# Quantised feed-forward stage: layer norms in groups of three tiles, attention weights requested at its start, and matmuls into an unread bank in two gaps

## The edit

GpSimd sends the weight requests behind the last matmul of the feed-forward part (f2_ready) and subtracts once the first product of the quantised layer is there (hq_mm); the maxima follow in between. The two layer norms ahead of the layer run by groups of three tiles; so does the one behind it. The bias ln2b is added to H by GpSimd. Some copies and roundings move from DVE to ACT or are merged, the second product is accumulated in six banks with its inner index outermost, and TensorE issues 16 and 12 matmuls of 384 columns into a bank that nobody reads, ahead of the first and of the second product.

```diff
-            pool.wait_ge(S["q_range"], 2)
-            pool.partition_all_reduce(qs[:, 16:18], qs[:, 14:16], P, RMAX).then_inc(S["q_range_all"], 1)
-            pool.wait_ge(S["ham_ready"], 1)
-            pool.partition_all_reduce(qs[:, 31:32], qs[:, 30:31], P, RMAX).then_inc(S["ham_all"], 1)
-            pool.wait_ge(S["or_ready"], 1)
-            pool.partition_all_reduce(qs[:, 42:44], qs[:, 40:42], P, RMAX).then_inc(S["or_all"], 1)
+            pool.wait_ge(S["x_kept"], TT)
+            pool.wait_ge(S["ld_mamba"], 128)
+            pool.tensor_tensor(H[:, :, :], H[:, :, :], ln2b[:, :].unsqueeze(1).to_broadcast([P, TT, D]), ALU.add)\
+                .then_inc(S["h_biased"], 1)
...
+            pool.wait_ge(S["q_stats"], 5)
+            pool.partition_all_reduce(qs[:, 16:18], qs[:, 14:16], P, RMAX).then_inc(S["ranges_all"], 1)
             pool.wait_ge(S["ld_att"], 16 * 11)
             pool.wait_ge(S["att_lead"], 16 * 9)
+            pool.wait_ge(S["hq_mm"], 1)
             pool.tensor_tensor(VLO[:, :], v_full[:, :], VH[:, :], ALU.subtract).then_inc(S["att_rest"], 1)
             pool.tensor_tensor(VBL[:, :], v_both[:, :], VBH[:, :], ALU.subtract).then_inc(S["att_rest"], 1)
             pool.tensor_tensor(QKL[:, :], qk_full[:, :], QKH[:, :], ALU.subtract).then_inc(S["att_rest"], 1)
             pool.tensor_tensor(QKBL[:, :], qk_both[:, :], QKBH[:, :], ALU.subtract).then_inc(S["att_rest"], 1)
+            pool.memset(Vt[:, :, :], 0.0).then_inc(S["const_ready"], 1)
+            pool.wait_ge(S["ham_ready"], 1)
+            pool.partition_all_reduce(qs[:, 31:32], qs[:, 30:31], P, RMAX).then_inc(S["ranges_all"], 1)
             pool.wait_ge(S["hi_ready"], KH)
             for k in range(2):
                 for par in range(2):
                     pool.memset(PR[k][par][:, :, L:2 * PW - L], 0.0).then_inc(S["const_ready"], 1)
                     pool.memset(PRT[k][par][:, L:2 * PW - L], 0.0).then_inc(S["const_ready"], 1)
-            pool.memset(Vt[:, :, :], 0.0).then_inc(S["const_ready"], 1)
+            pool.wait_ge(S["or_ready"], 1)
+            pool.partition_all_reduce(qs[:, 42:44], qs[:, 40:42], P, RMAX).then_inc(S["ranges_all"], 1)
...
+            def deviations(g, ready, n, done):
+                tiles3 = slice(3 * g, 3 * (g + 1))
+                act.wait_ge(ready, n)
+                nc.scalar.activation(std[:, tiles3], mv[:, tiles3, 1], ACT.Sqrt, bias=cst[:, 0:1]).then_inc(done, 1)
+            def tokens_out(g):
+                act.wait_ge(ln_turned, 3 + g + 1)
+                a, b = bank[2 * (g % 2)], bank[2 * (g % 2) + 1]
+                nc.scalar.copy(XTa[:, g * CM:(g + 1) * CM], a[:, 0:CM]).then_inc(ln_out, 1)
+                nc.scalar.copy(XTb[0:DB, g * CM:(g + 1) * CM], b[0:DB, 0:CM]).then_inc(ln_out, 1)
...
-            act.wait_ge(S["ln2_var"], TT)
-            nc.scalar.activation(std[:, 0:TT], mv[:, :, 1], ACT.Sqrt, bias=cst[:, 0:1]).then_inc(S["ln2_std"], 1)
-
-            ln(1)
-            act.wait_ge(S["q_gmax"], 1)
+                if t == 6:
+                    tokens_out(0)
+                if t % 3 == 2:
+                    deviations(t // 3, S["ln2_var"], t + 1, S["ln2_std"])
+                    if t == TT - 1:
+                        tokens_out(1)
+                    deviations(t // 3, ln_var, TT + t + 1, ln_std)
+            tokens_out(2)
+            for k in range(KH):
+                act.wait_ge(S["q2_turned"], k + 1)
+                nc.scalar.copy(q2t[:, k, :], bank[6 + k % 2][:, 0:D]).then_inc(S["q2_out"], 1)
+            act.wait_ge(S["q_stats"], 1)
             nc.scalar.activation(qs[:, 6:8], qs[:, 4:6], ACT.Sqrt).then_inc(S["q_sqrt"], 1)
             nc.scalar.activation(qs[:, 10:12], qs[:, 8:10], ACT.Sqrt).then_inc(S["q_sqrt"], 1)
-            act.wait_ge(S["q_fac"], 1)
+            act.wait_ge(S["ld_small"], 96)
+            act.wait_ge(S["q_stats"], 6)
...
+                act.wait_ge(S["q_clip"], c + 1)
+                nc.scalar.activation(UQ[0:n, c, :], UR[0:n, c, :], ACT.Identity, bias=qs[0:n, 62:63]).then_inc(S["q_ui"], 1)
+            for k in range(KH):
+                act.wait_ge(S["q1_turned"], k + 1)
+                nc.scalar.copy(q1t[0:DB, 1, k * P:(k + 1) * P], bank[4 + k % 2][0:DB, 0:P]).then_inc(S["q1_low"], 1)
...
+                if m not in ON_DVE:
+                    nc.scalar.activation(HG[:, m, :], HG[:, m, :], ACT.Identity, scale=qs[:, 33:34], bias=cst[:, 1:2]).then_inc(S["hr_ready"], 1)
...
+                if t == 6:
+                    turn(1, X, (0,))
+
+            turn(1, X, (1, 2))
...
+            def keep_busy(n):
+                for _ in range(n):
+                    mm(bank[5][:, 0:2 * D], identb[:, :], q2[:, 0, 0:2 * D], start=True, stop=True)
+            keep_busy(16)
             pe.wait_ge(S["q1_ready"], 1)
             for k in range(KH):
                 if k >= 2:
                     pe.wait_ge(S["q1_out"], k - 1)
+                    pe.wait_ge(S["q1_low"], k - 1)
                 elif k == 0:
                     pe.wait_ge(S["q2_out"], KH)
-                o = bank[6 + k % 2]
-                mm(o[:, 0:P], q1[:, k, 0:DA], identb[:, :], start=True, stop=True)
-                mm(o[0:DB, P:2 * P], q1[:, k, DA:D], identb[:, :], start=True, stop=True).then_inc(S["q1_turned"], 1)
+                mm(bank[6 + k % 2][:, 0:P], q1[:, k, 0:DA], identb[:, :], start=True, stop=True)
+                mm(bank[4 + k % 2][0:DB, 0:P], q1[:, k, DA:D], identb[:, :], start=True, stop=True).then_inc(S["q1_turned"], 1)
...
-            for n in range(6):
-                c, m = divmod(n, 2)
-                r = DA if m == 0 else DB
-                if n >= 4:
-                    pe.wait_ge(S["ot_ready"], n - 3)
-                for k in range(KH):
-                    if n == 0:
-                        pe.wait_ge(S["hi_ready"], k + 1)
-                    last = mm(bank[n % 4][0:r, 0:CH], q2t[:, k, m * DA:m * DA + r], HQ[:, k, c * CH:(c + 1) * CH],
+            keep_busy(12)
+            for k in range(KH):
+                pe.wait_ge(S["hi_ready"], k + 1)
+                for n in range(6):
+                    c, m = divmod(n, 2)
+                    r = DA if m == 0 else DB
+                    last = mm(bank[n][0:r, 0:CH], q2t[:, k, m * DA:m * DA + r], HQ[:, k, c * CH:(c + 1) * CH],
                               start=k == 0, stop=k == KH - 1)
-                last.then_inc(S["ot_mm"], 1)
+                    if k == KH - 1:
+                        last.then_inc(S["ot_mm"], 1)
...
+            for c, n, _x in blocks:
+                v.tensor_scalar(q2[0:n, c, :], qw2[0:n, c, :], -ROUNDER, None, ALU.add).then_inc(S["q2_ready"], 1)
...
+            def normalize(k, g):
+                tiles3 = range(3 * g, 3 * (g + 1))
+                for t in tiles3:
+                    v.bn_aggr(mv[:, t, :], stats[:, t, :]).then_inc(ln_var, 1)
+                dve.wait_ge(ln_var, k * TT + 3 * (g + 1))
+                dve.wait_ge(ln_std, STD_BASE[k] + g + 1)
+                st.add(v.reciprocal(rstd[:, 3 * g:3 * (g + 1)], std[:, 3 * g:3 * (g + 1)]))
+                st.wait()
+                for t in tiles3:
+                    v.tensor_scalar(X[:, t, :], H[:, t, :], mv[:, t, 0:1], rstd[:, t:t + 1], ALU.subtract, ALU.mult).then_inc(ln_x, 1)
...
+            for g in range(3):
+                tiles3 = range(3 * g, 3 * (g + 1))
+                for t in tiles3:
+                    dve.wait_ge(S["f2_out"], t + 1)
+                    st.add(v.tensor_tensor(SS[0:rows(t), t, :], G2[0:rows(t), t, :], X[0:rows(t), t, :], ALU.add))
+                    st.wait()
+                    st.add(v.bn_stats(stats[:, t, :], SS[:, t, :]))
+                st.wait()
+                for t in tiles3:
+                    v.bn_aggr(mv[:, t, :], stats[:, t, :]).then_inc(S["ln2_var"], 1)
+                dve.wait_ge(S["ln2_var"], 3 * (g + 1))
+                dve.wait_ge(S["ln2_std"], g + 1)
+                st.add(v.reciprocal(rstd[:, 3 * g:3 * (g + 1)], std[:, 3 * g:3 * (g + 1)]))
+                for t in tiles3:
+                    st.add(v.scalar_tensor_tensor(out=SS[:, t, :], in0=SS[:, t, :], scalar=mv[:, t, 0:1], in1=ln2w[:, :],
+                                                  op0=ALU.subtract, op1=ALU.mult))
+                st.wait()
+                dve.wait_ge(S["h_biased"], 1)
+                for t in tiles3:
+                    r = rows(t)
+                    st.add(v.scalar_tensor_tensor(out=H[0:r, t, :], in0=SS[0:r, t, :], scalar=rstd[0:r, t:t + 1], in1=H[0:r, t, :],
+                                                  op0=ALU.mult, op1=ALU.add))
+                st.wait()
+                for t in tiles3:
+                    st.add(v.bn_stats(stats[:, t, :], H[:, t, :]))
+                st.wait()
+                normalize(1, g)
+                if g:
+                    ranges(g - 1)
+            ranges(2)
             st.wait()
             for c, n, xt in blocks:
...
-            st.add(v.tensor_copy(csb[:, :], bank[4][:, 0:D]))
```

(163 more changed lines are left out.)

6 lines of the change are left out of this document (1 added, 5 removed).

## The program it belongs to

```python
def _L0_ffn_ref(x, w1, b1, w2, b2):
    cs = max|x| over tokens ** 0.5 / max|w1| over rows ** 0.5;  cs = 2.0 ** round_ln(cs)
    xq = fq_act_asym(x / cs)                     # scale from the minimum and maximum of all of x
    h = einsum('bnc,hc->bnh', xq, fq_weight(w1 * cs)) + b1
    hq = fq_act_sym(gelu(h))                     # scale from the maximum of all of h
    out = einsum('bnh,ch->bnc', hq, fq_weight(w2)) + b2
    return fq_act_asym(out)                      # scale from the range of all of out
...
h = h + _L0_attn_ref(_layernorm(h), ...)         # ends in feed-forward, gelu, and a layer norm with weight and bias
h = h + _L0_ffn_ref(_layernorm(h), w1, b1, w2, b2)
h = h + _L1_attn_ref(_layernorm(h), w_q, w_k, w_v, w_o, b_o)
h = h + _L1_ffn_ref(_layernorm(h), ...)
```

## The kernel as it stood

| | before |
|---|---|
| median of 3 runs | 828.4 us (lowest 827.64) |
| the profiled execution | 826.55 us, span 824.3 us |
| PE busy | 647.0 us (78%) |
| DVE busy | 512.7 us (62%) |
| ACT busy | 345.8 us (42%) |
| POOL busy | 287.1 us (35%) |
| chain of waits by engine | PE 53%, DVE 15%, issue 13%, POOL 7%, DMA 6%, ACT 4% |

### One profiled run, no edit

One profiled execution on the slowest core, in us unless ns is written; L12 is line 12 of the kernel. 1 busy time (PEld: TensorE's weight loads), 2 busy tenths in 40 slices (PEclk: granted clock), 3 DMA queues, 4 the chain that ended last, 5 costly groups with the idle time before them and its releaser, 6 DMA issues.

```text
span 824.3 us, 13176 instructions
## 1 busy us (share of the span) xinstructions
PE 647.0 (78%) x4834; PEld 568.7 (69%) x4834; DVE 512.7 (62%) x1288; ACT 345.8 (42%) x757; POOL 287.1 (35%) x287
## 2 busy tenths in 40 slices
PE   2249897979699435553589998779999999999994
PEld 2249665659698321122578886678899999999993
DVE  2288797975201597765077778335857787778761
ACT  0039644323331113731265664405225566555641
POOL 3641776844000000013532424130262255444533
PEclk9769998977799855565699999997999999999998
DMA  7800001141000400009200000100228677777743
GB/s 219 201 5 4 2 1 37 51 115 58 1 1 1 126 22 1 0 9 275 95 1 4 6 3 6 48 30 1 101 92 306 185 202 224 243 221 231 201 104 63
DMA packets 37062, 71.98 MB, mean 87 GB/s; under 512 B 6937, under 2 KB 27636, under 8 KB 34662
## 3 DMA queue, kind: packets, MB, share of 16 engines
q0 software_dynamic: 12528, 46.81, 19.3%
q1 hardware_dynamic: 24470, 24.33, 10.7%
HBM read 60.94 MB, written 10.67 MB: 87 GB/s over the span
## 4 chain that ended last, share of the span: by engine, by line
PE 53%; DVE 15%; issue 13%; POOL 7%; DMA 6%; ACT 4%; SPq 1%; POOLq 0%; DVEq 0%; ACTq 0%
PE bank L1700 8%; PE bank L1670 3%; PE bank L1667 3%; PE bank L1671 3%; PE bank L1669 3%; PE bank L1668 3%; PE bank L1388 2%; PE bank L1426 2%; POOL x_slots L825 2%; DMA v_both_lead<-in_w_v 2%; PE bank L1279 2%; PE bank L1538 1%; PE bank L1581 1%; PE bank L1415 1%; DVE big L1846 1%
## 5 line engine op out<-in xcount | busy, mean ns | idle before, releaser
L2233 DVE TENSOR_SCALAR big<-bank 128x256 f32<-128x256 f32 (+1 forms) x126 | 52.4, 416 | 52.4 <-PE bank L1671 52.1
L1175 ACT ACTIVATE big<-bank 128x256 f32<-128x256 f32 (+1 forms) x126 | 47.7, 379 | 45.6 <-PE bank L1671 45.6
L778 POOL TENSOR_TENSOR big<-big,arc 128x423 f32<-128x423 f32 (+1 forms) x48 | 37.8, 815 | 81.9 <-DVE arc L2196 81.9
L811 POOL DMA_INDIRECT total<-big,goal x32 | 54.2, 1694 | 23.3 <-ACT big L1165 14.4
L1667 PE MATMUL bank<-x_lead,w_lead 128*128 128x256 f32 x192 | 56.4, 294 | 0.0
L1670 PE MATMUL bank<-x_both,w_lead 128*128 128x256 f32 x192 | 54.5, 284 | 0.0
L1671 PE MATMUL bank<-x_both,w_rest 128*128 128x256 f32 x192 | 54.2, 282 | 0.0
L1669 PE MATMUL bank<-x_lead,w_rest 128*128 128x256 f32 x192 | 54.1, 282 | 0.0
L1668 PE MATMUL bank<-x_rest,w_lead 128*128 128x256 f32 x192 | 53.9, 281 | 0.0
L2176 DVE TENSOR_REDUCE amx<-bank 128x3 f32<-128x423 f32 (+1 forms) x48 | 25.9, 539 | 42.2 <-PE bank L1538 34.3
L2244 DVE SCALAR_TENSOR_TENSOR big<-big 128x256 f32<-128x256 f32 (+1 forms) x126 | 50.3, 412 | 0.0
(11 more groups left out here) (504 smaller groups left out, 2012.8 us busy)
## 6 DMA issues: line engine op xcount, KB each, us to landing
x_slots<-creg SPq DMA_DIRECT2D x2, 1552.0 KB, 17.9
big<-x_slots SPq DMA_DIRECT2D x16, 194.0 KB, 4.6
big<-in_patches SPq DMA_DIRECT2D x1, 1536.0 KB, 8.2
areg<-in_e_gate_up SPq DMA_DIRECT2D x1, 1536.0 KB, 24.1
shared_lead<-in_e_gate_up POOLq DMA_DIRECT2D x1, 1536.0 KB, 6.8
wreg<-in_ffn_w SPq DMA_DIRECT2D x1, 1152.0 KB
ffw_lead<-in_ffn_w POOLq DMA_DIRECT2D x1, 1152.0 KB, 6.0
out<-total SPq DMA_DIRECT2D x2, 423.0 KB
```

The costliest lines, as they stand in the source:

```text
L811: pool.indirect_dma_start(out=total, in_=YS[:, j % 2, q * D:(q + 1) * D], in_offset=None, out_offset=bass.IndirectOffsetOnAxis(ap=goal[:, ...
L1175: nc.scalar.activation(GS[:, n % 3, 0:w], bank[2 * (n % 2)][:, 0:w], ACT.Silu).then_inc(S["g_silu"], 1)
L2233: v.tensor_scalar(UM[:, n % 3, 0:w], bank[2 * (n % 2) + 1][:, 0:w], 10.0, -10.0, ALU.min, ALU.max).then_inc(S["u_clip"], 1)
```

## Measured

Run time went down by 3.2%.

The changed kernel takes 801.11 us (median of 10 runs, 797.76 to 802.43) against 828.12 us of the kernel before; the ratio is 0.9675, with a 95% interval of 0.9654 to 0.9697. It is 27 us faster. One of the ten runs before took 1127.95 us and counts as slow; the ratio is that of the fast runs alone. The profiled execution took 797.54 us, with a span of 795.4 us.

The account below looks back on a forecast made before the run. From last feed-forward gelu to first attention matmul, 123 us, a chain changing engine at every step was taken as the bound. Savings 13 + 9 + 7 + 3 + 1.5 + 5 - 1 = 37.5 off 828.4 gave 790.9, say 790 us, range 779 to 802.

Parts of the forecast that it names:

- The direction: Whole kernel: faster by over 2% was given a chance of 0.95, slower by over 2% 0.01.
- the two large terms: The two largest savings forecast: 13 us from requesting attention weights early, 9 us from running norms ahead of the quantiser by groups.
- the term for the second product: Behind 350.87 us: product overlapping the rounding, counted together with the last norm's statistics overlapping additions, about 5 us saved.
- The weights, 13 us forecast: Before the first attention matmul: weights requested at 277 us, transfer and subtractions hide under the quantiser; about 13 us go.
- The rival: Quantiser: GpSimd gets crowded weight transfers so late that it stops, about 830 us; chance of within 2% 0.04.
- The norms, 9 us forecast: From 277.33 to 301.53 us: by groups two thirds start earlier, but VectorE lags TensorE; 9 us saved, not 16.
- Weight rounding, 7 us forecast: From 301.53 to 322.87 us: weight rounding loses passes and copies moved to ScalarE or ahead; 7 of 21 us.
- The clock under the first product, 1.5 us forecast: First product: if unread matmuls raise the clock from 0.50, some 3 of 15.5 us go, counted half.
- Rounding ahead of the second product, 3 us forecast: From 322.87 to 350.87 us: two roundings move and one clip goes; 3 us saved.
- The second product beside the rounding, a part of 5 us forecast: Behind 350.87 us: product overlaps the rounding; with the norm's statistics, about 5 of the 35 us up to 386.
- the last norm's statistics beside the additions: Behind the second product, up to 386 us: statistics overlap the additions; part of the same 5 us saving.
- GpSimd's cost, 1 us forecast: GpSimd's subtractions may hold up the second maximum by 0 to 3 us and share VectorE's time; 1 us taken off.

## Looking back

### Why the prediction came out as it did

The forecast was 790 us, in a range of 779 to 802; measured were 801.11 us, inside it but at its far end. Some 38 us were to go, and 27 went. The direction and the two large terms held; the term for the second product had the wrong sign.

**The main cause.** Two parts carry the gain. The attention weights are requested at the start of the quantiser, so the first attention matmul comes 1.0 us after the tokens are ready instead of 13.7; with GpSimd's old order alone put back the tokens waited 17.1 us for the weights, and the kernel took 810.01 us, 8.7 us more by ratio, although in its profile the second product ran at the higher clock, which hides some 5 us. And the two layer norms ahead run by groups and in fewer passes, so the stage behind the last feed-forward matmul takes 13.9 us instead of 24.2; with these norms alone put back over all nine tiles the kernel took 809.24 us, 10.9 us more by ratio. In the stages of the two profiles these two parts are 23.0 us of 27.9. The rest is the quantiser's shorter rounding (4.6 us) and the last norm, whose statistics run beside the additions (2.9 us), both read from the two traces and not tried alone; 2.6 us are given back in the two stages with the products.

**The weights, 13 us forecast.** The wait between ready tokens and the first attention matmul was to go, and it shrank by 12.7 us. Right. The rival, that the weights would come so late that GpSimd stopped the quantiser, did not happen: GpSimd's first subtraction waited for the first product, not for a transfer.

**The norms, 9 us forecast.** The stage from the last feed-forward matmul to the range of the input shrank by 10.3 us. The size is right, the reason only in part. The forecast had two thirds of the 24 us starting earlier and a lag of VectorE behind TensorE taking much of that back. VectorE's first addition of the third group comes 1.6 us behind the last feed-forward matmul, which ends at 275.54, so the lag is small:

```profile
277.15 0.34 DVE L2073 TENSOR_TENSOR big<-big,X 128x192 f32<-128x192 f32 x1
```

From there to this group's last normalised tile it takes 8.0 us, where all nine tiles took 17.5 before, and transposes, copies and ranges behind it take 4.4 us, before 6.3. So a group's steps do not shrink to a third. The groups are not the whole of it either: two passes that took 1.96 us each over all nine tiles before, the norm's weight and its bias, are merged with another or done by GpSimd now, and what they are worth was not tried alone.

**Weight rounding, 7 us forecast.** 4.6 us. VectorE was to lose passes and copies that move to ScalarE. They did move, but ScalarE does them one after the other. In ScalarE's timeline of the changed kernel, the scaled input's last step stands ahead of the copies that empty TensorE's banks, and TensorE waits 2.67 us for the first of those copies:

```profile
301.23 2.36 ACT L1056 ACTIVATE big<-big,qs 128x1128 bf16<-128x1128 f32 x2 [2.30 <-DVE big L2171]
303.50 0.40 ACT L1059 CAST areg<-bank 64x128 bf16<-64x128 f32 x2
```
```profile
303.88 0.27 PE L1499 MATMUL bank<-identb,areg 128*128 128x128 bf16 x1 [2.67 <-ACT areg L1059]
```

The forecast took the passes off VectorE without putting them onto ScalarE's path. That is read from the trace and not tried alone.

**The clock under the first product, 1.5 us forecast.** Nothing. The 16 unread matmuls raised the granted clock from 0.50 to 1.00 some 10 us ahead of the product, and it was back at 0.50 before the product began. Without any unread matmuls the kernel took 801.21 us: this part of the change brings nothing that can be measured here.

**Rounding ahead of the second product, 3 us forecast.** 4.0 us. From the second maximum to the 31 matmuls that follow the last rounded piece the kernel before takes 11.0 us; the changed kernel with the second product's loops alone put back takes 7.0.

**The second product beside the rounding, a part of 5 us forecast.** This is the step that failed: a gain was forecast from starting the product under the rounding, and the exchange of loops that does it (the inner index outermost, over six banks) costs 9 us. From the second maximum to the third the kernel before takes 21.8 us, the changed one 23.6, and the changed one with these loops alone put back 17.5; as a whole that kernel took 792.23 us. The forecast took 350.87 us for the product's start. In the kernel before it had begun at 343.69, 3.8 us behind the maximum, with one matmul behind each rounded piece:

```profile
343.69 0.50 PE L1469 MATMUL bank<-big,areg 128*128 128x376 bf16 x1 [5.39 <-DVE big L2132]
```

So only 31 of 36 matmuls were left to move. Between the kernel with the loops alone put back and the changed one, these 31 come 4.0 us earlier (3.0 us behind the maximum instead of 7.0; in the changed kernel they are the product's first 31, with the loops put back its last). But 31 matmuls then take 13.7 us instead of 8.2, and 6.8 us follow from the first evacuation (ScalarE emptying a bank) to the third maximum, where 2.2 us follow the last evacuation with the loops put back, as in the kernel before. That is 5.5 and 4.6 us lost for 4.0 gained. Three things came with the exchange of loops that were not priced:

- Neighbouring matmuls now differ in width (128 and 64 weight columns). At a granted clock of 0.50 that spaces them 0.44 us apart on average (0.88 a pair); in the kernel before, within a bank, it was 0.31 (from 353.61 to 353.92 in its weight loads below). With the same loops but the equal widths together, the kernel took 796.47 us. The Trainium skill, TensorEngine Tiling (Array Packing), Key Properties, says that a change of tiling mode drains TensorE. The rows would fit such a drain, about 0.13 us at each change of width, but no run here shows whether 128 and 64 weight columns count as two modes.
- All six banks are finished together at the end, so the twelve range reductions (5.5 us) have nothing to hide behind; bank by bank they ran beside the product. This is the 4.6 us.
- Spaced like that, the product kept the clock at 0.50 to its end, in all three profiles in which it began at 0.50 (the changed kernel, that without unread matmuls, and that with the norms put back). In the kernel before it rose to 1.00 at about 357 us, inside the product, and inside the product it rose too with the loops put back and with equal widths together.

```profile
353.61 0.15 PEld L1469 LDWEIGHTS bank<-big,areg 128*128 128x128 bf16 x1 [0.16 <-issue]
353.92 0.15 PEld L1469 LDWEIGHTS bank<-big,areg 128*128 128x128 bf16 x1 [0.16 <-issue]
```

How the 5.5 us divide between width and clock isn't separated fully, since a denser product also came with a raised clock. With 24 unread matmuls instead of 12 the clock was up from the product's start, its first 31 matmuls took 8.5 us with the width still alternating, and the kernel took 795.5 us. The other part of the forecast 5 us, the last norm's statistics beside the additions, brought 2.9.

**GpSimd's cost, 1 us forecast.** 0.8 us, at the second maximum, but not because a subtraction was in the way: GpSimd had been idle 5.64 us when it began.

### What to carry to other kernels

When a chain crosses engines, look at its last wait first: a transfer that is requested behind work it does not need is worth its whole wait once it is requested early. An exchange of loops that lets a product start sooner should be priced with everything that follows from the order: the shapes of neighbouring matmuls, and what its consumers can still overlap. Unread matmuls helped in these runs only where they ended just before the real ones began (0.5 us with 24 of them) and the clock was up by then; look at the granted clock of the stage that they are meant for.

### What the runs showed of the hardware that was not expected

- A change between 128 and 64 weight columns from one matmul to the next costs about 0.13 us at a granted clock of 0.50 (0.44 on average against 0.31 us for 376 columns). The weight loads then leave 0.32 us between them, about what such a matmul takes in an even row; between equal widths they leave 0.16 us. The first product, which alternates 128 and 64 contraction rows, has nearly the same spacing, 0.43 us (starts at 306.20, 306.62 and 307.05 in the changed kernel), which no run tried to avoid.
- After 12 unread matmuls the clock did not always rise. In the changed kernel's profile they took 4.02 us and it stayed at 0.50 to the product's end. In that of the kernel with GpSimd's old order, with the same 4.02 us, it rose as the product began (product 15.91 and 9.89 us). In that with the norms put back it rose while they ran, at about 334, and was back at 0.50 from 338, as the product began 2.83 us after them (15.91 us). So what so short a stretch does to the clock differed between these executions.
- The second maximum over partitions begins 0.85 us after its input where subtractions and a memset stand before it in GpSimd's program (up to 1.36 us in the other profiles with that order), and 0.09 us after where another maximum does. The third, behind memsets alone, begins 0.1 us after. The cause was not tried.
